# Two-byte broadcast rows of edge sources and targets in the first stage of a graph network kernel

### What is the reference?

```python
def _L0_gnn_ref(x, pairlist, f_ij, f_ij_cutoff, W_in, W_f1, b_f1, W_f2, b_f2, W_o1, b_o1, W_o2, b_o2):
    h = x @ W_in
    Wij = ssp(f_ij[:, 0, :] @ W_f1 + b_f1) @ W_f2 + b_f2
    idx_i = pairlist[0]          # sources
    idx_j = pairlist[1]          # targets, sorted
    x_ij = h[idx_j] * Wij * f_ij_cutoff
    agg = jax.ops.segment_sum(x_ij, idx_i, num_segments=n_atoms)
    out = ssp(agg @ W_o1 + b_o1) @ W_o2 + b_o2
    return out
# ssp(x) = softplus(x) - log(2)
h = jnp.maximum(_layernorm(x, axis=-1), 0.0)
x = x + _L0_gnn_ref(h, edge_index, edge_attr3_1x20, edge_weight1, ...)
# three more layers follow, each with a gather of rows and a segment_sum
```

### What was edited?

Two DRAM tensors of two-byte integers are added. GpSimd's queue casts the rows of sources and of targets into them once, in the prologue, with two DMAs; SyncE waits for both before the first stage. The loads of each chunk then broadcast 2,048 bytes to each partition instead of 4,096, and the row buffers are two-byte views of the same places. The comparisons of VectorE stand as they were and read the two-byte rows.

```diff
+I16 = mybir.dt.int16
...
+    narrow = {n: nc.dram_tensor(f"narrow_{n}", [CHUNKS, CHUNK], I16, kind="Internal").ap() for n in ("src_row", "dst_row")}
...
-        dst_row = [top[:, (2 + r) * CHUNK:(3 + r) * CHUNK].bitcast(I32) for r in range(ROWS)]
-        src_row = [acc[:, r * CHUNK:(r + 1) * CHUNK].bitcast(I32) for r in range(ROWS)]
+        dst_row = [top[:, (2 + r) * CHUNK:(2 + r) * CHUNK + CHUNK // 2].bitcast(I16) for r in range(ROWS)]
+        src_row = [acc[:, r * CHUNK:r * CHUNK + CHUNK // 2].bitcast(I16) for r in range(ROWS)]
...
+        narrowed = sem("narrowed")
...
-                sp.dma_start(src_row[st.r], a["src_row"][:, bass.ds(st.c * CHUNK, CHUNK)]
-                             .to_broadcast([P, CHUNK])).then_inc(rows_at[st.r], 16)
+                sp.dma_start(src_row[st.r], narrow["src_row"][bass.ds(st.c, 1), :].to_broadcast([P, CHUNK])).then_inc(rows_at[st.r], 16)
...
-                sp.dma_start(dst_row[st.r], a["dst_row"][:, bass.ds(st.c * CHUNK, CHUNK)]
-                             .to_broadcast([P, CHUNK])).then_inc(rows_at[st.r], 16)
+                sp.dma_start(dst_row[st.r], narrow["dst_row"][bass.ds(st.c, 1), :].to_broadcast([P, CHUNK])).then_inc(rows_at[st.r], 16)
...
             sp.wait_ge(table_out, 16 * TABLE_DMAS[0])
+            sp.wait_ge(narrowed, 32)
...
+            for n in narrow:
+                pool.dma_start(narrow[n], a[n].rearrange("o (c e) -> (o c) e", e=CHUNK)).then_inc(narrowed, 16)
             pool.wait_ge(pool_consts, 5)
```

### What did one profiled run look like?

How to read it: one execution, slowest core, us unless ns; L and a number is a source line. 1 busy time by engine, 2 the same in 40 slices (tenths; PEclk the granted TensorE clock), 3 DMA queues, 4 the chain that set the end, 5 groups by cost and what they waited for, 6 DMA issues and landing times.

```text
span 5151.8 us, 85066 instructions
## 1 busy us (share of the span) xinstructions
PE 4103.2 (80%) x25393; PEld 3526.8 (68%) x25393; DVE 3026.5 (59%) x10842; ACT 1786.2 (35%) x4226; POOL 3385.3 (66%) x3028
## 2 busy tenths in 40 slices
PE   2988888888888654888888885788876999869997
PEld 1665666556666454777777774666675999869996
DVE  3786666667667536777777764444444444434445
ACT  2665555555555433333333433222222000100001
POOL 0777777777777815777777735767644777457773
PEclk8999999999999876888888877999997999989998
DMA  6898888788888642222222212211115887567884
GB/s 202 210 208 182 183 187 178 177 185 186 182 185 187 129 109 65 56 55 55 54 55 55 54 29 66 53 49 50 49 31 206 287 294 281 179 229 281 291 294 155
DMA packets 516297, 768.12 MB, mean 149 GB/s; under 512 B 139247, under 2 KB 430680, under 8 KB 502520
## 3 DMA queue, kind: packets, MB, share of 16 engines
q0 software_dynamic: 189696, 201.26, 21.8%
q10 hardware_dynamic: 128128, 383.42, 20.3%
q1 hardware_dynamic: 198008, 177.89, 12.8%
HBM read 545.25 MB, written 217.03 MB: 148 GB/s over the span
## 4 chain that ended last, share of the span: by engine, by line
PE 40%; DMA 19%; issue 17%; DVE 12%; POOL 7%; DVEq 2%; SPq 1%; ACT 1%; POOLq 0%; ACTq 0%
DMA sums<-G,idx 18%; PE psCD L1330 8%; PE psF L1330 7%; POOL sums L741 7%; PE psCD L1249 5%; PE psCD L1303 3%; PE psA L1239 3%; PE psE L1303 3%; PE psCD L1315 3%; PE psF L1315 3%; DVE S L1881 2%; DVE G L1790 1%; PE psCD L1254 1%; DVEq L509 1%; DVE early L1870 1%
## 5 line engine op out<-in xcount | busy, mean ns | idle before, releaser
L716 POOL DMA_INDIRECT G<-table,idx x1352 | 1283.6, 949 | 778.6 <-issue 598.7
L741 POOL DMA_INDIRECT sums<-G,idx x832 | 1312.7, 1578 | 444.9 <-issue 203.6
L698 POOL DMA_INDIRECT G<-table,idx x832 | 785.8, 945 | 288.6 <-issue 252.0
L1187 PE MATMUL psB<-arena 128*128 128x300 f32 x1664 | 581.4, 482 | 251.8 <-ACT stage L909 213.3
L1187 PEld LDWEIGHTS psB<-arena 128*128 128x128 f32 x1664 | 317.4, 213 | 435.7 <-issue 304.1
L1330 PE MATMUL psCD<-arena,stage 128*128 128x192 f32 x2548 | 438.6, 330 | 0.0
L1330 PE MATMUL psF<-arena,stage 128*128 128x192 f32 x2548 | 431.3, 326 | 0.0
L828 ACT ACTIVATE arena<-psB,dinv 128x128 f32<-128x128 f32 x84 | 23.0, 378 | 1172.2 <-PE psB L1109 1160.5
L1330 PEld LDWEIGHTS psCD<-arena,stage 128*128 128x128 f32 x2548 | 419.6, 193 | 0.0
L1330 PEld LDWEIGHTS psF<-arena,stage 128*128 128x128 f32 x2548 | 411.8, 190 | 0.0
L909 ACT COPY stage<-psB 128x300 f32<-128x300 f32 x832 | 325.3, 426 | 239.4 <-PE psB L1187 233.2
(11 more groups left out here) (293 smaller groups left out, 8386.3 us busy)
## 6 DMA issues: line engine op xcount, KB each, us to landing
arena<-adjacency ACTq DMA_DIRECT2D x104, 2400.0 KB
adjacency<-stage ACTq DMA_DIRECT2D x416, 300.0 KB
acc<-in_src_row SPq DMA_DIRECT2D x104, 512.0 KB
arena<-in_dst_row SPq DMA_DIRECT2D x104, 512.0 KB
G<-table,idx POOLq DMA_INDIRECT x2184
sums<-G,idx POOLq DMA_INDIRECT x832
sums<-arena SPq DMA_DIRECT2D x4, 3300.0 KB, 25.5
table<-stage SPq DMA_DIRECT2D x28, 448.0 KB, 3.0
```

What stands on the lines that cost most here:

```text
L698: pool.indirect_dma_start(G[st.r][:, t * width:(t + 1) * width], None, tables[n], bass.IndirectOffsetOnAxis(ap=idx[st.r][:, t:t + 1], axis ...
L716: pool.indirect_dma_start(G[at.r][:, t * D:(t + 1) * D], None, tables[n], bass.IndirectOffsetOnAxis(ap=idx[at.r][:, t:t + 1], axis=0)).the ...
L741: pool.indirect_dma_start(sums_dram[t % SUMS], bass.IndirectOffsetOnAxis(ap=idx[st.r][:, t:t + 1], axis=0), G[st.r][:, t * TW:(t + 1) * TW ...
L1187: M.matmul(build_ps_1[q], lo, keys[:, q * HKEYS:(q + 1) * HKEYS], start=True, stop=True).then_inc(built["counted"], 1)
```

### What were the times without the change?

| | before |
|---|---|
| median of 3 runs (lowest to highest) | 5158.31 us (5143.35 to 5161.18) |
| profiled execution, time | 5153.6 us |
| profiled execution, span | 5151.8 us |
| mean granted clock of TensorE | 0.901 |
| PE busy | 4103.2 us, 80% |
| POOL busy | 3385.3 us, 66% |
| DVE busy | 3026.5 us, 59% |
| ACT busy | 1786.2 us, 35% |
| mean DMA rate | 149 GB/s |
| row loads of sources and targets | 2 x 104, 512 KB each |

### What did the forecast say?

POOL's scatter-adds were taken to bound the first stage, at least 14.8 of 16.1 us a chunk. Half of the 135 us excess, about 65 us, was taken as gained with the casts hidden, giving 5093 us, range 5020 to 5148 us.

### What happened to the run time?

Faster: a run takes 1.7% less time than it did.

| | before | after |
|---|---|---|
| median (lowest to highest), 4 runs each | 5153.64 us (5143.35 to 5161.18) | 5065.66 us (5059.66 to 5071.99) |
| ratio, 95% interval | | 0.9831 [0.9808, 0.9853] |
| profiled execution, span | 5151.8 us | 5069.0 us |
| first to last scatter-add (start) | 1673.9 us | 1585.1 us |
| POOL's idle time behind landings of scatter-adds | 158.5 us | 72.0 us |

A forecast was written before the change was run, and what follows sets the result against it.

The forecast's parts named there:

- What sets the pace: First stage: POOL's 832 indirect scatter-adds, 1542 ns plus about 0.31 us issue each, at least 14.8 us of 16.1 us a chunk.
- The size of the term: First stage: half of the 135 us excess over POOL's floor is gained, about 65 us; adjacency writes and scatter-adds' traffic stay.
- The mechanism: First stage: landings share DMA engines 84% busy; halved row loads save about 1.4 us of 13.5 us busy per chunk.
- The prologue: Prologue: two casting DMAs should be hidden, as POOL waits 53.0 us for DVE and row loads start at 117.3 us.
- strongest way to a slower kernel: Prologue: element-by-element casts land late, delaying the first row load some 100 us, about 5195 us; slower by over 0.5%: 0.06.
- The comparisons: DVE's three comparisons read two-byte integers but still write f32, about one element a cycle; no change expected, DVE not the limit.
- PE close behind: First stage: PE, busy 219 of 258 us, is close behind POOL at 13.6 us a chunk; waits on ACT leave little room.

### Why the prediction came out as it did

The forecast was 5093 us with a range of 5020 to 5148 us. The kernel takes 5065.66 us for 5153.64 us before, ratio 0.9831 [0.9808, 0.9853]. Point by point:

**What sets the pace: right.** The forecast had POOL's 832 indirect scatter-adds bound the first stage, with 1542 ns and 0.31 us of issue each as a floor, and the wait for an earlier one to land as the part that can be won. From first to last they now span 1585.1 us for 1673.9 us, 88.8 us less, and POOL's idle time behind landings fell from 158.5 to 72.0 us, 86.5 us less. That is nearly the whole gain.

**The size of the term: too small.** The forecast took half of the 135 us by which the 1673.9 us of before exceed the floor, about 65 us, because it laid part of the wait on the adjacency writes and on the scatter-adds' own traffic. The chip gave 88.8 of the 135 us, about two thirds. Counted as the forecast did, with 0.31 us of each wait as issue, the waits held 105.8 us before and 13.4 us after: not half but nearly all of them went. Late landings stand almost all at the row loads: of the 122 scatter-adds of before that took over 6.9 us from start to landing, 121 are among the 198 that started within 2 us of a source row's load, and one among the other 626. From 2 to 5 us behind that load the adjacency writes hold 0.01 of the DMA engines, so they don't delay these landings. Their 383.42 MB stayed, and the waits went.

**The mechanism: right in where, wrong in what.** The forecast argued with the DMA engines' load: 84% busy, and an estimated 1.4 us of 13.5 us per chunk saved. SyncE's queue in fact fell from 12.8% to 10.8% of the span, about 1.1 us a chunk. But the runs show that this sum is not what decides. After the change the engines are as busy as before (83%). With all four-byte rows kept and only the target row's load issued 5.65 us after the source row's instead of 0.82 us (and a 64 KB load behind it with it), they are 93% busy and move 198 GB/s for 185 GB/s, and the kernel takes 5054.58 us, ratio 0.9796 [0.978, 0.9813]. So **the main cause of the gain is the smaller burst**. Before, SyncE issues loads of 1,024 KB of rows and 80 KB of attributes within about 1.2 us. A scatter-add issued at that moment often lands only after the three behind it have been issued, and since the next one to the same of the four tables must wait for it, POOL stands idle for up to 3.3 us. The two-byte rows halve the burst, and the longest wait is 1.8 us; with the two loads apart it is 1.1 us.

The DMA packets in the trace show it directly. The table has the shares of the 16 DMA engines' time that went to the scatter-adds and to SyncE's loads from 2 to 5 us behind the issue of a source row's load (the mean over the chunks, without the first and the last four), then the scatter-adds out of 824 that took over 6.9 us to land, and POOL's idle time behind landings less 0.31 us for each wait.

| kernel | ratio | share of scatter-adds | share of SyncE's loads | over 6.9 us | idle time, us |
|---|---|---|---|---|---|
| before | 1 | 0.06 | 0.84 | 122 | 105.8 |
| the change | 0.9831 | 0.16 | 0.73 | 30 | 13.4 |
| four bytes, each row in two loads of 512 columns | 0.9840 | 0.15 | 0.77 | 59 | 22.4 |
| four bytes, each row in two loads of 64 partitions | 0.9827 | 0.25 | 0.73 | 39 | 16.0 |
| four bytes, target row's load apart | 0.9796 | 0.41 | 0.50 | 10 | 4.6 |
| four-byte copies read, one load each | 1.0084 | 0.06 | 0.88 | 153 | 135.4 |

In the kernel before, a burst leaves the scatter-adds 0.06 of the engines for these 3 us; in each faster kernel they get more, whether the bytes are fewer, cut or moved.

**What the cast itself gives.** Copies of the rows in DRAM that keep four bytes made the kernel slower, 5183.43 us, ratio 1.0084 [1.0066, 1.0102]. Made but not read they cost nothing clear (1.0014 [0.9999, 1.0028]). So reading rows from the new tensors costs some 0.7% (about 36 us, the difference of the two ratios, taken on different chips), and the narrowing gives about 130 us (1.0084 less 0.9831, of 5154 us) in one-load form; the net is the 88 us measured. The forecast had no such term of place; it and the too small share of the waits partly made up for each other, so that 5093 us came within 27 us of the measured time is in part luck. Why the new tensors are slower to read is open; their address was not varied. Whether two-byte rows pay the same price there is also open: no run read two-byte rows from elsewhere.

**Two theories that fell.** That the bytes alone count: each four-byte row cut into two loads of 512 columns moves every byte of before and takes 5059.75 us, ratio 0.9840 [0.9819, 0.9861]. That the length of a piece counts, 2 KB instead of 4 KB to a partition: the same cut made across the partitions, with 4 KB pieces, takes 5055.02 us, ratio 0.9827 [0.9798, 0.9855]. What the two cuts share is that four row loads are issued instead of two, over more time (rows and attributes in 2.2 and 2.9 us, for 1.2 us before); which of the two helps is open for them, while the run with the target row's load moved shows that time alone can do it. The Trainium skill, "DMA: Bandwidth & Descriptors", section "Queues, rings and completion order", says that each DMA engine takes turns between the queues packet by packet, where a packet holds several descriptors. If a shorter piece makes a shorter packet, a shorter piece ahead should shorten a scatter-add's turn; no difference in time between the two cuts can be seen here (0.9840 and 0.9827), so if this acts, another term hides it. The section "Issuing engines are not separate DMA queues" of the same page says that transfers issued from different engines run on the same 16 DMA engines and interleave; the trace agrees, as the moment of SyncE's loads decides when POOL's scatter-adds land (longest wait 3.3 us together, 1.1 us apart).

**The prologue: right.** The two casting DMAs are issued at 10.07 and 10.92 us, inside a wait of POOL for VectorE that ends at 63.9 us, for 63.4 us before; the first row load starts at 119.2 us for 117.3 us. The forecast's strongest way to a slower kernel, casts that land late and hold the first row load back, did not happen.

**The comparisons: right.** The forecast expected VectorE's three comparisons to take as long on two-byte numbers. Two of them take 1221 ns for 128x1024 numbers either way, with four-byte results; the third, on tiles of 128x128, takes 344 ns for 342 ns.

**PE close behind: of little weight.** The forecast expected TensorE, 219 us busy of 258 us in one stretch of the first stage, to leave little room. After the change it is 221 us busy of these 258 us at a chunk every 15.2 us instead of 16.1 us, so each chunk takes it less, 13.0 us for 13.7 us, at a mean granted clock of 0.96 of 2.4 GHz for 0.93.

### What carries over to other kernels?

When a chain of small transfers waits for landings, look in the timeline at what else was issued in the microseconds around the late ones. Here big loads that went out together delayed just those, and moving one of them by 5 us gave as much as halving the bytes of both (0.9796 against 0.9831), without a prologue, a copy or a cast. The share of time in which the DMA engines are busy doesn't tell whether they bound the kernel: the kernel with the lowest ratio here had it at 0.93 and the slowest at 0.83. A change that moves data to a new tensor as well as narrowing it should be tried with the move alone, since here the move took back between a quarter and a third of what the narrowing gave.

### What did the hardware show unexpectedly?

- Rows broadcast from an internal DRAM tensor made the kernel 0.7% slower than the same rows from the input tensor (1.0084 [1.0066, 1.0102] read, 1.0014 [0.9999, 1.0028] made and not read). The cause is open.
- Two loads of half the size, issued behind each other (SyncE's queue spent 0.8 us on the two of 512 columns and 1.1 us on the two of 64 partitions, for 0.33 us on one), carried the same bytes with two fifths of the waiting behind scatter-adds (62.7 and 62.5 us for 158.5 us), with 2 KB and with 4 KB pieces alike.
- TensorE's mean granted clock rose. The stretch of 118 to 1700 us, first before, then after:

```profile
118.00:1700.00 1582.00, 1334.68 (x6945) 967.12 (x6946) 1105.70 (x3569) 922.76 (x2081) 1213.63 (x769) 0.94 0.84 188
```

```profile
118.00:1700.00 1582.00, 1353.03 (x7280) 988.26 (x7280) 1154.80 (x3743) 968.59 (x2185) 1286.49 (x814) 0.97 0.83 161
```

  It went from 0.94 to 0.97 of 2.4 GHz, the upper of its two levels (the lower is 1.2 GHz), with 1353 us busy for 1335 us. No run here tells how much of the gain this carried.
